# The rounding number of an 8-bit FFN, kept as bf16 instead of fp32

**Profiler page.** The page is one execution under the profiler, slowest core; times in us unless marked ns, Lnnn a source line. Parts: engine busy times, 40 slices in busy tenths (PEclk is TensorE's granted clock), DMA queues, the critical chain, the costliest instruction groups (busy, mean ns, idle before and its releaser), DMA issues.

```text
span 516.1 us, 9900 instructions
## 1 busy us (share of the span) xinstructions
PE 453.2 (88%) x3485; PEld 329.4 (64%) x3485; DVE 406.8 (79%) x1106; ACT 297.5 (58%) x643; POOL 380.4 (74%) x381
## 2 busy tenths in 40 slices
PE   3578999999999999999999999999999996746663
PEld 2325676776766767676867777777777764634441
DVE  4787777879798888888888797978887763569995
ACT  1358475766665756565857676675848583143330
POOL 3469687877787878787878787878797753149994
PEclk9878999999999999999999999999999998869996
DMA  8728465654454546474656556373524211003444
GB/s 289 212 51 194 108 136 136 114 142 104 121 126 125 121 117 131 107 139 89 153 111 142 151 95 172 75 174 74 153 53 72 52 43 41 1 0 137 163 161 192
DMA packets 111553, 61.63 MB, mean 119 GB/s; under 512 B 103808, under 2 KB 104704, under 8 KB 109456
## 3 DMA queue, kind: packets, MB, share of 16 engines
q1 hardware_dynamic: 110624, 59.79, 46.9%
q10 hardware_dynamic: 880, 1.21, 0.8%
HBM read 27.43 MB, written 8.39 MB: 69 GB/s over the span
## 4 chain that ended last, share of the span: by engine, by line
PE 64%; DVE 21%; ACT 6%; issue 4%; DMA 3%; POOL 1%; ACTq 0%; POOLq 0%; SPq 0%; DVEq 0%
PE banks L878 7%; PE banks L930 6%; PE banks L947 6%; PE banks L948 6%; PE banks L949 6%; PE banks L931 5%; PE banks L955 4%; PE banks L956 4%; PE banks L957 4%; PE banks L965 4%; PE banks L966 4%; PE banks L978 3%; PE banks L977 3%; DVE x L859 3%; DVE r_parts L854 3%
## 5 line engine op out<-in xcount | busy, mean ns | idle before, releaser
L362 POOL TENSOR_TENSOR r_parts<-h,r_parts 128x512 f16<-128x512 f32 x64 | 75.7, 1185 | 26.8 <-ACT r_parts L452 24.9
L437 ACT ACTIVATE v<-x,rows 128x256 f32<-128x256 f32 x64 | 34.7, 591 | 67.9 <-POOL rows L354 67.9
L947 PE MATMUL banks<-w_hi,rT_hi 128*128 128x256 f16 x256 | 70.5, 276 | 3.0 <-DMA rT_lo<-r_parts 3.0
L948 PE MATMUL banks<-w_lo,rT_hi 128*128 128x256 f16 x256 | 70.6, 276 | 0.0
L949 PE MATMUL banks<-w_hi,rT_lo 128*128 128x256 f16 x256 | 70.5, 275 | 0.0
L358 POOL TENSOR_TENSOR rT_lo<-rT_hi,rT_lo 128x512 f16<-128x512 f32 x32 | 37.4, 1167 | 37.4 <-ACT rT_lo L442 37.4
L965 PE MATMUL banks<-rT_lo,H 128*128 128x256 f16 x256 | 58.5, 278 | 2.3 <-POOL rT_lo L358 2.3
L878 PE MATMUL banks<-u_hi,H 128*128 128x257 f16 x256 | 58.0, 285 | 2.2 <-DVE H L599 2.2
L966 PE MATMUL banks<-rT_lo,H 128*128 128x256 f16 x256 | 58.4, 277 | 0.0
L930 PE MATMUL banks<-HT,m_hi 128*128 128x512 f16 x128 | 50.4, 394 | 8.0 <-DVE m_lo L609 7.6
L424 ACT ACTIVATE m_hi<-banks,rows 128x256 f16<-128x256 f32 x64 | 28.9, 472 | 48.7 <-DVE rows L605 48.7
(11 more groups left out here) (159 smaller groups left out, 1219.3 us busy)
## 6 DMA issues: line engine op xcount, KB each, us to landing
v<-in_adj_dram SPq DMA_DIRECT2D x16, 1024.0 KB, 5.9
x<-in_x_dram SPq DMA_DIRECT2D x16, 512.0 KB, 6.5
out_dram<-x SPq DMA_DIRECT2D x16, 512.0 KB, 2.6
v<-in_L_gnn_W_dram SPq DMA_DIRECT2D x2, 512.0 KB, 11.7
rT_hi<-r_parts SPq DMA_TRANSPOSE x64, 3.1
rT_lo<-r_parts SPq DMA_TRANSPOSE x64, 2.4
b_all<-in_L_gnn_b_dram ACTq DMA_DIRECT2D x1, 256.0 KB, 6.7
v<-in_L_gnn_gamma_dram ACTq DMA_DIRECT2D x1, 256.0 KB, 7.6
```

Source lines behind the costliest of these rows:

```text
L362: nc.gpsimd.tensor_tensor(r_lo[:, t, :], h[:, t, :], r_hi[:, t, :], ALU.subtract).then_inc(r_lo_done, 1)
L947: nc.tensor.matmul(dst, rT_hi[:, t, k, :], w2_hi[:, k, :], start=(k == 0), stop=False)
L948: nc.tensor.matmul(dst, rT_hi[:, t, k, :], w2_lo[:, k, :], start=False, stop=False)
```

**Old kernel.**

- measured, 3 runs: median 519.0 us (518.8 to 520.44)
- the profiled execution: 517.88 us, its span 516.1 us
- TensorE busy over the span: 88%
- VectorE busy over the span: 79%
- GpSimd busy over the span: 74%
- ScalarE busy over the span: 58%
- 480 to 490 us, in the FFN stage: VectorE busy 9.86 us of 10, GpSimd 9.17, TensorE 6.03, ScalarE 3.65

**Task.**

```python
def _L0_ffn_ref(x, weight):
    FP8_MAX = 448.0
    x2d = x.reshape(-1, K)
    x_amax = jnp.max(jnp.abs(x2d))
    x_scale = FP8_MAX / jnp.maximum(x_amax, 1e-12)
    x_fp8 = jnp.clip(x2d * x_scale, -FP8_MAX, FP8_MAX).astype(jnp.float8_e4m3fn)
    ...
    res = jnp.matmul(x_fp8.astype(jnp.float32), w_fp8.astype(jnp.float32).T)
    out = res * (1.0 / x_scale * (1.0 / w_scale))
    return out.reshape(B, S, N).astype(x.dtype)

x = x + _L0_gnn_ref(_layernorm(x, axis=-1), adj, ...)
x = x + _L0_ffn_ref(_layernorm(x, axis=-1), L0_ffn_weight)
```

**Change tried.** ScalarE multiplies by a scale that has the factor 2^20 in it, so `q_abs` already has the size of the rounding number, and writes it as bf16. VectorE then only takes the maximum with a floor (that carries the same factor), from bf16 to bf16. Before, it took the maximum and multiplied by 2^20 - 1, from fp32 to fp32. The sum and the subtraction read the bf16 number; both still calculate in fp32. One small instruction makes the second scale.

```diff
+    ROUND_UP = float(2 ** 20)
...
-        ffn_scale = small(8)
+        ffn_scale = small(12)
...
-        q_abs = [h[:, 2 * p:2 * p + 2, :].rearrange("p a b -> p (a b)") for p in range(2)]
+        q_abs = [h[:, p, :].bitcast(BF16) for p in range(2)]
         q_sum = [r_parts[:, p, :, :].rearrange("p a b -> p (a b)").bitcast(FP32) for p in range(2)]
-        q_rounder = [H[p][:, :, :].rearrange("p a b -> p (a b)").bitcast(FP32) for p in range(2)]
+        q_rounder = [H[p][:, 0:2, :].rearrange("p a b -> p (a b)").bitcast(BF16) for p in range(2)]
...
                 nc.scalar.activation(q_abs[n % 2], vT_banks[n % 2].rearrange("p k c -> p (k c)"), ACT.Abs,
-                                     scale=ffn_scale[:, 4:5]).then_inc(q_abs_done, 1)
+                                     scale=ffn_scale[:, 8:9]).then_inc(q_abs_done, 1)
...
             link(nc.vector.reciprocal(ffn_scale[:, 3:4], ffn_scale[:, 2:3]))
+            nc.vector.tensor_scalar(ffn_scale[:, 8:9], ffn_scale[:, 3:4], FP8_MAX, ROUND_UP, ALU.mult, ALU.mult).then_inc(ffn_scales_done, 1)
             nc.vector.tensor_scalar(ffn_scale[:, 4:5], ffn_scale[:, 3:4], FP8_MAX, None, ALU.mult).then_inc(ffn_scales_done, 1)
-            dve.wait_ge(ffn_scales_done, 1)
+            dve.wait_ge(ffn_scales_done, 2)
...
-                    nc.vector.tensor_scalar(q_rounder[par], q_abs[par], ROUND_FLOOR, ROUND_SCALE, ALU.max, ALU.mult).then_inc(q_rounder_done, 1)
+                    nc.vector.tensor_scalar(q_rounder[par], q_abs[par], ROUND_FLOOR * ROUND_UP, None, ALU.max).then_inc(q_rounder_done, 1)
                     dve.wait_ge(q_rounder_done, n + 1)
                     nc.vector.scalar_tensor_tensor(q_sum[par], vT_banks[par].rearrange("p k c -> p (k c)"), ffn_scale[:, 4:5],
                                                    q_rounder[par], ALU.mult, ALU.add).then_inc(q_sum_done, 1)
```

**Estimate beforehand.** VectorE was taken to set the FFN stage's pace, its period falling from 3.23 to 2.96 us per graph. Sixteen graphs at 0.27 make 4.3 us; 519.0 less 4.3 is 514.7 us, range 512.2 to 517.2.

**Effect.** Faster: a run takes 1.4% less time than it did.

The kernel after takes 511.6 us (median of 4 runs, 509.41 to 513.47), the kernel before 518.9 us in the 4 runs beside them (517.71 to 520.44). The ratio is 0.9856, with a 95% interval of 0.9809 to 0.9903: 5.0 to 9.9 us less.

What follows compares the result with a forecast made beforehand.

Steps and rivals of the forecast that it cites:

- VectorE's three instructions per graph follow each other without a gap: FFN stage: rounding number 0.84 us, sum 1.20 and output 1.19 make VectorE's period of 3.23 us per graph.
- The data pass: VectorE's rounding instruction: the part growing with the elements, about 0.54 us, halves in 16 bit; 0.41 us alone, 0.27 less.
- The step that failed: FFN stage, VectorE's rounding instruction beside GpSimd: it took 0.81 us and should fall to about 0.55.
- Sixteen equal terms: FFN stage: sixteen graphs at 0.27 us each make 4.3 us, all on the path.
- this branch: FFN stage: if the rounding instruction falls to 0.4 us even under contention, the time is 513 us or less.
- GpSimd's relief: FFN stage: the shorter rounding instruction holds GpSimd's pair up less, so it falls from 2.96 to about 2.7 us.
- The forecast's own sum: FFN stage: GpSimd's pair at about 2.7 us with its 0.28 of waiting fits in a period of 2.96.
- The extra scale instruction: ScalarE: one more scale instruction, some 0.2 us, hides behind ScalarE's first pass of 1.1 us.

**Why the change gained more than predicted.**

**What sets the time.** The prediction said that in the FFN stage VectorE's three instructions per graph follow each other without a gap, so that whatever comes off one of them comes off the period. That was right. The period fell from 3.23 to 2.85 us, the sum and the output kept their 1.20 us each, and the stage fell from 57.14 to 50.81 us. These 6.3 us are nearly all of the 6.5 by which the spans of the two profiled executions differ, and the greater part of the 7.3 us between the medians (518.9 and 511.6).

**The main cause.** VectorE's rounding instruction holds 0.45 us of each graph where it held 0.84. Of these 0.39 us, 0.27 are its data pass, which went from 0.54 to 0.27 us as it became bf16 on both sides, and 0.12 are a wait for an instruction of GpSimd, which went away because GpSimd's subtraction became shorter with a bf16 operand (1.28 to 1.17 us). Two runs show the two parts one at a time. With bf16 on VectorE but an fp32 operand for GpSimd, the instruction took 0.53 us, a graph 2.96 and the stage 52.8. With VectorE reading fp32 and writing bf16, so that GpSimd had its bf16 operand but VectorE the slow rate, it took 0.69 us, a graph 3.12 and the stage 55.1. VectorE's rate alone is thus worth 4.35 us of the stage, GpSimd's narrower operand alone 2.05, and together they make 6.4, beside the 6.33 measured.

**The data pass** was sized rightly. From 0.68 us for 1024 elements and 1.22 for 2048 the prediction took 0.54 us as the part that grows, halved it, and came to 0.41 us; the instruction takes 0.42. The Trainium skill states the ratio (VectorE: DVE Perf Modes, The perf-mode tier table): a tensor_scalar in SBUF runs at twice the basic rate in fp32 and at four times in bf16. The runs agree, 0.27 us a pass for 0.54. Both sides have to be bf16: with bf16 read and fp32 written the instruction took 0.81 us beside GpSimd, as before the change, and a graph 3.23; with fp32 read and bf16 written it took 0.69.

**The step that failed** is the rounding instruction beside GpSimd. The prediction saw that it took 0.81 us there and 0.68 alone, carried the 0.13 us between them over, as a toll for working beside GpSimd, and wrote 0.55 for after. It was 0.42. The 0.13 us were no slowing down in proportion but a wait for the end of an instruction, and such a wait depends on when the one ends and the other begins. Before the change GpSimd's first half ended 0.25 us after VectorE's instruction had started. About 0.14 us of that hid behind the fixed part of the instruction (what is left of 0.68 without its pass), and the other 0.11 to 0.12 showed. After it, GpSimd ends 0.13 us after the start, so all of it hides. The sum left this out.

With 0.39 for 0.27 in each of its sixteen graphs the sum would have been 6.2 us off 519.0, or 512.8, inside the range. Sixteen equal terms are themselves a rough count: the first two graphs had no such wait, and the third a longer one (its instruction took 1.53 us before the change, 0.66 after it). The two about even out. The prediction named this branch (0.4 us under contention, 513 or less) but gave it no chance of its own, and the mean of 1483 ns for GpSimd's two halves hid what one narrow window shows: the first takes 1.28 us, the second 1.72. The 0.68 us that the rows ahead of the prediction give for a time when GpSimd is idle were not quite that either. GpSimd started 0.16 us behind that instruction, and it was GpSimd's that grew, to 1.65 us; with GpSimd truly idle VectorE's took 0.69 (457.11 us), so the size stands.

**That it is a wait for a whole instruction** was shown by giving GpSimd both halves in one instruction. It took 2.13 us for 2.46 of the pair, and VectorE's instruction of 0.42 us took 1.44, ending 0.28 us after GpSimd's end. A graph rose from 2.85 to 3.87 us, and the run took 528.5. The Trainium skill has this as an exclusive lock (SBUF — State Buffer, Who interferes with whom): a VectorE instruction that uses both of its ports and a GpSimd instruction shut each other out, and whoever is first holds the ports to its end. The runs agree. What they add is the time from GpSimd's end to VectorE's: one pass, 0.56 us before the change and 0.28 with bf16 on both sides, so the fixed part of the instruction had passed by then.

**GpSimd's relief** was estimated as well, and too small: the pair was to fall from 2.96 to about 2.7 us and fell to 2.46. Some 0.27 of it is the shorter hold by VectorE (the second half took 0.44 us more than the first before, 0.18 after), 0.23 the bf16 operand in both halves. The forecast's own sum was a little off, too: 2.7 and 0.28 of waiting are 2.98 us, which do not quite fit in 2.96. With 2.46 it didn't matter. A pair that is done sooner gives nothing on the path while VectorE sets the pace; at the end of the stage, where the chain runs through GpSimd, it gave 0.2 of the 0.6 us.

**The extra scale instruction** cost nothing, as forecast. The new scale is made where the old one was, and ScalarE's first pass starts 0.18 us behind the start of that instruction (455.56 us; 0.19 behind 455.70 before the change). The old scale comes behind it, takes 0.14 us and is done while ScalarE works.

**What stays open.** The medians differ by 1 us more than the stage explains, and without that microsecond the time would have lain inside the range. The graph stage, in which no edit changed an instruction, ended anywhere from 454.8 to 459.0 us in the six profiled executions of this document. The two in which it was longest, 458.8 and 459.0, part from the others in the first 60 us, almost 400 us ahead of the first changed instruction. The same stretch before the change and in the run with fp32 read and bf16 written (time window, length, busy us and instructions of TensorE, its weight loads, VectorE, ScalarE and GpSimd, TensorE's granted clock, DMA share, GB/s):

```profile
50.00:60.00 10.00, 9.98 (x71) 6.69 (x70) 6.98 (x18) 3.80 (x9) 6.16 (x8) 1.00 0.13 28
...
50.00:60.00 10.00, 9.26 (x59) 5.04 (x57) 6.40 (x21) 4.27 (x10) 5.54 (x7) 0.83 0.06 15
```

The granted clock has two levels, 1.2 and 2.4 GHz; 1.00 is all at 2.4, and a mean below it mixes them. In the two long ones TensorE had been busy for about 6 to 7 us of each 10 from 20 to 50 us, the mean clock from 30 to 40 us was 0.66 (0.83 or 1.00 in the others), and only they still had 0.83 at 50 to 60 us. The kernel that wrote fp32 from a bf16 input, with an FFN stage of 57.11 us like that of before, also came out 2.7 us below the kernel before (interval 0.9 to 3.8), though five of its seven runs took the times, within half a microsecond, that before took at the same mean clock. So the microsecond outside the stage can well be such a difference between executions. Why a kernel meets one more often than another isn't shown. The 6.3 us rest on the stage's own rows and don't depend on it.

**What to carry to other kernels.**

When two engines work side by side and one's instruction is longer there than alone, look at each single instance and ask whether the excess is a wait for the other's end; then work out anew who ends when after the change, instead of carrying the excess over. A narrower type is worth counting on every engine that reads it: here about a third of the stage's gain (2.0 of 6.3 us) came from the engine that wasn't the bottleneck. And beside such a wait, cutting the other engine's work into shorter instructions can be worth more than the fixed cost that it adds: with GpSimd's work in one piece instead of two GpSimd had less to do, and the stage took 14 us more.

**What the runs showed of the hardware beyond that.**

- GpSimd's subtraction of 512 elements took 1.28 us with both inputs in fp32 and 1.17 with the second in bf16, the output being bf16 in both. With 1024 elements it took 2.13, so I estimate about 0.96 us per 512 elements and 0.2 fixed.
- The wait for the other engine is in no view of waits. It makes the instruction longer and counts as busy: the 1.44 us of the pass that needs 0.42 stand as VectorE's busy time.
- A fixed 0.14 us at VectorE's start (0.68 us less a pass of 0.54) can pass while GpSimd still holds on; only what goes beyond it costs time. With GpSimd's end 0.13 or 0.14 us behind VectorE's start nothing was lost (0.42 us in bf16, 0.69 at the slow rate); with 0.25 us, 0.11 to 0.12 us was (0.53 and 0.81).
- VectorE's sum, which reads PSUM and one operand in SBUF, took 1.28 us in every graph, with GpSimd idle in the first and busy in the later ones.
